# Self-attention's rotary rotation in four wide VectorE instructions per half step, with signed full-width tables

### What does this kernel compute?

```python
B, T, D, H = (4, 512, 256, 16)
HD = D // H                      # 16
qkv = (h @ Wqkv).reshape(Bb, Tt, H, 3 * hd)
q, k, v = (qkv[..., :hd], qkv[..., hd:2 * hd], qkv[..., 2 * hd:])
inv_freq = 1.0 / 10000.0 ** (jnp.arange(0, hd, 2, dtype=jnp.float32) / hd)
ang = jnp.arange(Tt, dtype=jnp.float32)[:, None] * inv_freq
sin, cos = jnp.sin(ang)[None, :, None, :], jnp.cos(ang)[None, :, None, :]

def rope(t):
    t1, t2 = (t[..., :half], t[..., half:])
    return jnp.concatenate([t1 * cos - t2 * sin, t1 * sin + t2 * cos], -1)
q, k = (rope(q), rope(k))
scores = jnp.einsum('bqhd,bkhd->bhqk', q, k) / math.sqrt(hd)
probs = jax.nn.softmax(causal(scores), axis=-1)
attn = jnp.einsum('bhqk,bkhd->bqhd', probs, v).reshape(Bb, Tt, d) @ Wproj
```

### Which lines change?

The cosine and sine tables are widened from 8 to 16 columns a head: (cos, cos) and (-sin, sin). The head's both halves, of queries and keys together, are multiplied by the first table in one instruction of 256 columns; two of 128 columns multiply each half into the other's place by the second; one sum of 256 columns adds the two. The table is repeated over queries and keys by a stride of 0. The tables take twice the space and twice the load.

```diff
-        self.tmp = self.sb.sb("ropetmp", [P, 4, 2, 2 * HG, HD // 2])
+        self.tmp = self.sb.sb("ropetmp", [P, 2, 2 * HG, 2, HD])
...
-        for i, (part, table) in enumerate(((0, 1), (1, 0), (0, 0), (1, 1))):
-            for c in range(2):
-                j = nc.vector.tensor_tensor(self.tmp[:, i, c, :, :], src[:, :, c, part * hw:(part + 1) * hw],
-                                            self.rope[:, table, th, :], ALU.mult)
-        j.then_inc(self.rotated, 1)
+        pairs, tmp = src[:, :, 0:2, :], [self.tmp[:, i, :, :, :] for i in range(2)]
+
+        def both(table):
+            return ap_of(table, 0, [table.ap[0], table.ap[1], [0, 2], table.ap[2]])
+        nc.vector.tensor_tensor(tmp[0], pairs, both(self.rope[:, 1, th, :]), ALU.mult)
+        nc.vector.tensor_tensor(tmp[1][:, :, :, 0:hw], pairs[:, :, :, hw:HD], both(self.rope[:, 0, th, 0:hw]), ALU.mult)
+        nc.vector.tensor_tensor(tmp[1][:, :, :, hw:HD], pairs[:, :, :, 0:hw], both(self.rope[:, 0, th, hw:HD]),
+                                ALU.mult).then_inc(self.rotated, 1)
         eng.wait_ge(self.rotated, n)
         nc.vector.nop().then_inc(self.freed["dve"], 1)
-        nc.vector.tensor_tensor(self.qr[:, :, th, 0:hw], self.tmp[:, 0, :, :, :], self.tmp[:, 1, :, :, :], ALU.subtract)
-        nc.vector.tensor_tensor(self.qr[:, :, th, hw:HD], self.tmp[:, 2, :, :, :], self.tmp[:, 3, :, :, :],
+        nc.vector.tensor_tensor(self.qr[:, :, th, :].rearrange("p c t e -> p t c e"), tmp[0], tmp[1],
                                 ALU.add).then_inc(self.summed, 1)
         eng.wait_ge(self.summed, n)
...
-        rope = es.enter_context(nc.sbuf_tensor("l0_rope", [P, 2, QT * HG, HD // 2], F32))
+        rope = es.enter_context(nc.sbuf_tensor("l0_rope", [P, 2, QT * HG, HD], F32))
...
-    tab = np.stack([np.sin(ang), np.cos(ang)]).astype(np.float32)
+    sin, cos = np.sin(ang), np.cos(ang)
+    tab = np.stack([np.concatenate([-sin, sin], 1), np.concatenate([cos, cos], 1)]).astype(np.float32)
```

More of the change, by code:

```diff
@@ L2513, in constants @@
     ang = np.arange(S, dtype=np.float32)[:, None] * inv.astype(np.float32)
-    tab = np.stack([np.sin(ang), np.cos(ang)]).astype(np.float32)
-    tab = tab.reshape(2, QT, P, 1, HD // 2).transpose(2, 0, 1, 3, 4)
-    c["c_rope"] = np.ascontiguousarray(np.broadcast_to(tab, (P, 2, QT, HG, HD // 2)).reshape(P, 2, QT * HG, HD // 2))
+    sin, cos = np.sin(ang), np.cos(ang)
+    tab = np.stack([np.concatenate([-sin, sin], 1), np.concatenate([cos, cos], 1)]).astype(np.float32)
+    tab = tab.reshape(2, QT, P, 1, HD).transpose(2, 0, 1, 3, 4)
+    c["c_rope"] = np.ascontiguousarray(np.broadcast_to(tab, (P, 2, QT, HG, HD)).reshape(P, 2, QT * HG, HD))
     tri = np.where(np.arange(P)[None, :] <= np.arange(P)[:, None], 0, NEG).astype(np.float32)
```

### What does the profiler show before the change?

One profiled execution on the slowest core, in us unless ns is written; L12 is line 12 of the kernel. 1 busy time (PEld: TensorE's weight loads), 2 busy tenths in 40 slices (PEclk: granted clock), 3 DMA queues, 4 the chain that ended last, 5 costly groups with the idle time before them and its releaser, 6 DMA issues. The chain is left out here.

```text
span 2313.3 us, 36414 instructions
## 1 busy us (share of the span) xinstructions
PE 1664.5 (72%) x11696; PEld 952.4 (41%) x11760; DVE 1556.2 (67%) x6738; ACT 923.6 (40%) x1764; POOL 122.2 (5%) x131
## 2 busy tenths in 40 slices
PE   5865500394635888885269995289999999996898
PEld 3544300143534555544236664133333333333565
DVE  5699999899665888863701113477777777753897
ACT  1444432352002666662021110136667666663332
POOL 3000000000000000000420003200000000000000
PEclk9866655697776999998579997569999999998899
DMA  3111110244001000000543301622232221101000
GB/s 123 64 53 58 61 61 28 71 150 164 2 24 47 10 11 7 4 2 21 213 159 112 116 28 57 143 67 64 43 59 48 46 37 33 24 1 38 1 19 19
DMA packets 92869, 132.22 MB, mean 57 GB/s; under 512 B 11784, under 2 KB 69698, under 8 KB 91294
## 3 DMA queue, kind: packets, MB, share of 16 engines
q1 hardware_dynamic: 84468, 109.76, 16.9%
q10 hardware_dynamic: 5168, 12.85, 1.5%
q0 software_dynamic: 3072, 7.53, 1.0%
HBM read 87.57 MB, written 43.40 MB: 57 GB/s over the span
## 5 line engine op out<-in xcount | busy, mean ns | idle before, releaser
L1216 DVE CUSTOM_DVE_ANT_0 xam_junk<-xam_s,xa_mask_q 128x512 bf16<-128x512 f32 x512 | 339.5, 689 | 151.0 <-PE xam_s L1121 150.0
L1289 ACT ACTIVATE xam_exp<-xam_s 128x512 f32<-128x512 f32 x512 | 301.4, 598 | 184.1 <-PE xam_s L1155 129.9
L1121 PE MATMUL xam_s<-xa_kT,xa_qT 96*128 96x512 bf16 x512 | 202.0, 397 | 16.0 <-DVE xam_max L1216 12.6
L1152 PE MATMUL xam_s<-xa_qT,xa_kT 99*128 99x512 bf16 x512 | 197.2, 385 | 9.1 <-ACT xam_exp L1289 8.9
L1155 PE MATMUL xam_s<-xa_mask_k,identb 128*128 128x512 bf16 x452 | 172.7, 382 | 0.0
L450 DVE TENSOR_TENSOR_SCAN cost<-m,cost,dist_chunk 128x33 f32<-128x33 f32 x576 | 163.9, 285 | 0.1
L368 PE MATMUL ps_d<-xnT,ctxT 128*32 128x112 f32 (+4 forms) x3168 | 102.4, 300 | 75.7 <-ACT x_sb L518 37.5
L1216 DVE CUSTOM_DVE_ANT_0 l0m_junk<-l0m_s,l_tri_q 128x128 bf16<-128x128 f32 (+3 forms) x256 | 118.9, 488 | 45.7 <-PE l0m_s L1121 43.1
L1168 PE MATMUL xam_o<-xam_exp,xa_vt 128*32 128x512 f32 x1024 | 137.2, 605 | 0.0
L817 PE MATMUL ps_e<-near,start_terms 128*128 128x512 f16 x66 | 19.7, 299 | 161.5 <-DMA lag<-c_lag 161.5
L368 PEld LDWEIGHTS ps_d<-xnT,ctxT 128*32 128x32 f32 x3168 | 91.3, 159 | 107.6 <-ACT x_sb L518 47.1
(11 more groups left out here) (321 smaller groups left out, 3342.5 us busy)
## 6 DMA issues: line engine op xcount, KB each, us to landing
exw_w<-L_ffn_W SPq DMA_DIRECT2D x16, 1024.0 KB, 7.8
xa_kT<-keys_d SPq DMA_DIRECT2D x96, 128.0 KB, 4.6
dist_chunk<-dist SPq DMA_DIRECT2D x36, 264.0 KB
values_d<-kv_values SPq DMA_DIRECT2D x16, 512.0 KB, 2.6
xa_mask<-mask_BxSxS_ik SPq DMA_DIRECT2D x4, 2048.0 KB, 12.4
xa_vt<-values_d SPq DMA_DIRECT2D x16, 512.0 KB, 6.6
keys_d<-kv_keys SPq DMA_DIRECT2D x16, 384.0 KB, 2.5
x_sb<-x SPq DMA_DIRECT2D x2, 2048.0 KB, 11.4
```

The lines of the kernel that those rows point to most:

```text
L1121: nc.tensor.matmul(ps1[n % 2][:, 0:w], qT[0:STK, slot(g, h), qt * P:(qt + 1) * P], kT[0:STK, slot(g, h), f * 512:f * 512 + w], start=True, ...
L1152: nc.tensor.matmul(o[:, q0:512], kT[:, slot(g, h), kt * P:(kt + 1) * P], qT[:, slot(g, h), q0:512], start=True, stop=False)
L1216: nc.vector.tensor_tensor_reduce(junk[:, n % NJ, 0:w], ps1[n % 2][:, 0:w], heads.bias_q(g, qt, f), 1.0, NEG * 4, ALU.add, ALU.max, mx[:, g ...
L1289: nc.scalar.activation(ebuf[at % NE][:, q0:512], ps2[at % 2][:, q0:512], ACT.Exp).then_inc(exped, 1)
```

### How long did it take before?

| | |
|---|---|
| median of 3 runs | 2316.79 us (2315.02 to 2317.43) |
| profiled execution | 2315.32 us, its span 2313.3 us |
| busy in the span | PE 1664.5 us (72%), VectorE 1556.2 us (67%), ScalarE 923.6 us (40%) |
| rotations in the trace | 32 half steps, from 715.3 to 1003.9 us |
| 766 to 802 us: busy of 36 us | PE 30.61, VectorE 30.19, ScalarE 23.01; granted TensorE clock 1.00 |
| 838 to 874 us: busy of 36 us | PE 30.34, VectorE 30.18, ScalarE 21.97; granted TensorE clock 0.98 |
| load of the table | 128 KB, 3.3 us from issue to landing |

### Faster or slower?

Change in run time: -0.30%.

The kernel with the change takes 2310.15 us (median, 2305.28 to 2312.83) against 2316.47 us before; the ratio is 0.9970, with a 95% interval of 0.9960 to 0.9981. The profiled execution has a span of 2304.4 us (2313.3 before). Of all executions reported here one, 2446.63 us at a mean granted clock of 0.754 with the kernel that has one more sum, is left out of that kernel's ratio though not of its median, which is 2313.98 us without it.

The account below looks back on a forecast made before the run. VectorE and TensorE share two score buffers in self-attention, so either can hold up the other. 16 x 0.35 = 5.6 us saved less 0.4 us load, net about 5.2; forecast 2311.4 us, 8 in 10 between 2305.5 and 2316.5.

Parts of the forecast that it names:

- The half step's new length: One rotation half step on VectorE: products 0.84 us, wait 0.15, sum 0.43, about 1.42 us instead of 1.77, 0.35 less.
- Only the second half step counts: In self-attention, the first half step's gain becomes VectorE idling; only the second's 0.35 us a step reaches the end.
- the prediction's other reading: After the second half step, VectorE runs on without a gap through the splits; no size of its own.
- The sum: Over self-attention's sixteen steps: 16 x 0.35 = 5.6 us saved, less 0.4 us of load, net about 5.2 us, 0.22%.
- the table's doubled load: Ahead of the stage: the load grows by 128 KB, an estimated 0.4 us more at 350 GB/s.
- A step, set at about 18 us: Self-attention runs in steps of about 18 us, sixteen in all, VectorE busy 30 of each 36 us.
- The other side: Rotation's four-level patterns cost twice 1.1 ns a column: 0.85 us added per half step, 8 us over sixteen, 2325 us; slower 0.08.

### Why was the prediction right?

The forecast was 2311.4 us from 2316.79, a gain of 5.4 us or 0.23%; the prediction's own sum gives 5.2 us, 0.22%. Measured were 2310.15 us (ratio 0.9970, interval 0.9960 to 0.9981), and in a second comparison 2310.23 us against 2318.09 (0.9965, 0.9952 to 0.9979).

The main cause: a step of self-attention is shorter by what VectorE saves in the second of its two rotations, 19.01 us before and 18.63 after, because from that rotation on VectorE works through maxima and splits without a gap, 9.0 us before and 8.6 after, while TensorE's score matmuls wait for the maxima in this run.

**The half step's new length.** It was predicted from the time of one instruction by its width: 1.42 us from the first product to the next instruction. Measured: 1.42 us. For the half step of before the prediction set 1.77 us, although its own reading of the trace was 1.80; so its saving of 0.35 us is too small by 0.03, and 0.38 was measured. The work by columns is the same, 768 a half step; six fixed costs went. Out of PSUM an instruction of 64 columns starts 131 ns after the last, one of 128 columns takes 0.20 us to the next start and one of 256 columns 0.34 us, so four times the columns cost 2.6 times the distance. The Trainium skill, page "VectorE: DVE Perf Modes", section on the TRN2 errata, gives (N + 151) / 0.96 ns for the time of a float32 `tensor_tensor` add of N columns, as measured there at 512 and 2048; by it 64, 128 and 256 columns last an estimated 224, 291 and 424 ns. The traces of sums and products here agree within 5%, with 214, 280 to 292 and 420 to 426.

**Only the second half step counts.** The prediction read it from two waits: after the first half step VectorE stood idle 0.83 us for TensorE, after the second TensorE stood 0.58 us for VectorE. That held. With the first half step alone wide, the idle time grew to 1.22 us, the step stayed at 19.02 us and the kernel took 2318.91 us against 2316.27. With the second alone wide the step was 18.62 us and the kernel took 2305.53 us. One thing is finer than the wait of 0.58 us tells. That is the wait of a weight load; the matmul's own was 0.40 us, and the change used it up. With 0.11 us less again in the half step, the sum running without the no-operation ahead of it, the step still fell by 0.12 us, because TensorE waited for the next maxima, behind the first split (0.73 us before, 0.66 with the change, 0.54 in that run). So the prediction's other reading, that VectorE runs on without a gap through the splits, carries the gain.

**What carries it is VectorE's time, not ScalarE's earlier start alone.** The change also lets ScalarE copy the values 0.3 us earlier. With one more sum on VectorE and ScalarE released as early as with the change, the gain went: 2315.35 us against 2316.27, step 18.96 us. Moving ScalarE's release behind the sum was meant as the opposite test, but the copy started no later (0.97 us after the first product), so that a later release would cost nothing isn't shown. Half step against step, the kernels lie on one line: 1.80 us and 19.01, 1.75 and 18.96, 1.42 and 18.63, 1.31 and 18.51.

**The sum.** 16 x 0.35 = 5.6 us were counted, less 0.4 us for the table's doubled load. The load can't be seen: with the narrow instructions reading out of the wide tables the ratio was 1.0003 (0.9994 to 1.0012), and the load of 256 KB landed 3.2 us after its issue, 3.3 for 128 KB. The direct gain is 0.38 us in each of 13 full steps, 4.9 us, and an estimated 0.4 us in the first interval. A step, set at about 18 us, took 19.01. These errors are small and cancel: 5.2 us were forecast net, and the direct gain is an estimated 5.3.

**The term that was missing is TensorE's clock.** In the profiled pair self-attention lost 8.7 us between the first and the last step's maxima, not 4.9. Behind a stretch in which TensorE had been busy 0.34 to 0.78 of the time, its clock stood at half for 3.4 us and the step was 0.95 us longer. There were four such steps before and two after, 1.9 us, and the stage's beginning had a granted clock of 0.69 before and 0.79 after, where the first interval was shorter by 1.8 us. The median of eight runs moved by 6.3 us, less than the profiled pair; how often the clock fell in the runs without a profile isn't known. So the total came out near the forecast in part by luck: the direct gain was foreseen, the share that goes with the clock was not, and it differs between pairs of runs (6.3 and 7.9 us for the same change). That the shorter wait is why it fell less often is argued, not shown: over all traces, two kernels with steps of 19.0 us had four stretches of half clock in the steady part and one had six, one with 18.96 had three, those with 18.62 or 18.63 had two, the one with 18.51 none.

**The other side** that was named, patterns that cost twice a column, did not come: 256 columns in the new patterns last as long as 256 in the old ones.

### What carries over to other kernels?

Where two engines hold each other up by turns, ask of each place where time is saved which engine is waiting just behind it: a saving ahead of an engine's own wait becomes idle time, the same saving ahead of the other's wait shortens the step in full. Look past the first wait: the next one on the same engine's run may carry the gain further. Narrow instructions are worth merging for their fixed cost even where no column is saved, and the times by shape of the trace before give the new length to the hundredth of a microsecond. A no-operation between a wait and the instruction that others wait for costs time of its own, 0.11 us here; and one that stands behind an instruction did not wait for that instruction's end, so where a semaphore is counted is read from the trace and not from the program's order.

### What was not expected of the hardware?

TensorE's clock falls to half inside a steady, 85% busy stage: 3.4 us at 0.50, at 814, 872, 930 and 988 us in the kernel before, 58 us apart, which is three steps with one lengthened. Ahead of the first of them TensorE had been busy 0.34 to 0.78 of each microsecond for three, with no idle time of its matmuls longer than 0.72 us. The narrow instructions with wide tables, whose step is the same, have them at 813, 871, 929 and 987 us; the change has them at 791 and 866 us, and at 790 and 865 in its second trace. In the kernel before and the one with narrow instructions they keep step with the pipeline, and with the change they come again at the same place in its second trace. With the first half step alone wide they are not regular (774, 815, 835, 893, 951 and 972 us). So a change of 0.38 us in a step can come with a change of the clock that moves the time as well; that the one brings the other isn't shown. The Trainium skill, page "TensorE: Matmul & The Clock Gate", Part 1, gives the clock two states, 1.2 and 2.4 GHz, while at most two cores of a die are busy; the traces agree, with values between 0.50 and 1.00 only in stretches that hold both.
